# Layer 1 attention: q and k projected once per batch, and the stacks of a pair of heads filled by transfers

### What is the reference?

```python
def _L1_cond_ref(x, subject_id, weight, bias):          # y
    return jnp.einsum('bnh,boh->bno', x, weight[subject_id]) + bias[subject_id][:, None, :]

def _L1_attn_ref(x, Wq, bq, Wk, bk, Wv, bv, Wo, bo):    # x is y here
    q = (x @ Wq + bq).reshape(B, S, H, Hd).transpose(0, 2, 1, 3)
    k = (x @ Wk + bk).reshape(B, S, H, Hd).transpose(0, 2, 1, 3)
    v = (x @ Wv + bv).reshape(B, S, H, Hd).transpose(0, 2, 1, 3)
    scores = jnp.einsum('bhsd,bhtd->bhst', q, k) / jnp.sqrt(jnp.float32(Hd))
    attn = jax.nn.softmax(jnp.where(causal, scores, -inf), axis=-1)
    out = jnp.einsum('bhst,bhtd->bhsd', attn, v).transpose(0, 2, 1, 3).reshape(B, S, D)
    return out @ Wo + bo
...
x = x + _L1_attn_ref(_L1_cond_ref(x, ...), ...)
```

### What does the change do?

q and k of a batch are projected once, with plain weights (4 banks, 24 matmuls), right after the linear map of that batch. ACT and DVE add the bias and split the result into `qk_hi` and `qk_lo`, four operations each per batch. The stacks have 4 slots and are filled by 10 transfers per pair, SBUF to SBUF, from the sync queue; the shift rows move to rows 96 and 97 and the constant row of `k_st` is written once. Row scores use banks 0 to 3, the weight sums bank 4. The last group of a batch is kept after the map of the next one.

```diff
-SHIFT_ROW, SHIFT = 3 * HD, 64.0
+SHIFT_ROW, SHIFT = 6 * HD, 64.0
+STACKS = 4
...
-    wqk_hi = sb("wqk_hi", [P, 2, DC, PAIRS * P], F16)
+    wqk_hi = sb("wqk_hi", [P, 2, DC, D], F16)
...
-    q_st = sb("l1_q_st", [P, 3, S], F16)
-    k_st = sb("l1_k_st", [P, 3, 2, S], F16)
+    qk_hi = sb("qk_hi", [P, 2, DC, S], F16)
+    qk_lo = sb("qk_lo", [P, 2, DC, S], F16)
+    q_st = sb("l1_q_st", [P, STACKS, S], F16)
+    k_st = sb("l1_k_st", [P, STACKS, 2, S], F16)
...
     @block.sync
-        for i, arrived in enumerate(qk_in):
-            sp.dma_start(stage[:, piece(i)], t["wqk"][:, piece(i)]).then_inc(arrived, 16)
+        sp.dma_start(stage, t["wqk"]).then_inc(w_in, 16)
+        sp.wait_ge(cleared, 4)
+        sp.wait_ge(const_in, ALL_CONSTS)
+        for a in range(2):
+            row = SHIFT_ROW + a
+            sp.dma_start(k_st[row:row + 1, :, a, :], t["shift_row"]).then_inc(shift_rows, 16)
+        sp.wait_ge(shift_rows, 32)
...
+        def stack(b, p):
+            if p >= STACKS:
+                sp.wait_ge(pe_s, b * H + 2 * (p - STACKS) + 2)
+            elif type(b) is not int:
+                sp.wait_ge(pe_s, b * H + 2 * (p - STACKS) + 2)
+            slot, arrived = p % STACKS, stack_in[p % STACKS]
+            rows, chunk = slice((p % 4) * 2 * HD, (p % 4 + 1) * 2 * HD), p // 4
+            for n, part in enumerate((qk_hi, qk_hi, qk_lo)):
+                sp.dma_start(q_st[2 * HD * n:2 * HD * (n + 1), slot, :], part[rows, 0, chunk, :]).then_inc(arrived, 16)
+            sp.dma_start(q_st[SHIFT_ROW:SHIFT_ROW + 2, slot, :], no_shift[:, :]).then_inc(arrived, 16)
+            for a in range(2):
+                of = slice(rows.start + HD * a, rows.start + HD * a + HD)
+                for n, part in enumerate((qk_lo, qk_hi, qk_hi)):
+                    at = 2 * HD * n + HD * a
+                    sp.dma_start(k_st[at:at + HD, slot, a, :], part[of, 1, chunk, :]).then_inc(arrived, 16)
+
+        def stacks(b):
+            sp.wait_ge(qk_lo_done, (b + 1) * 2 * DC)
+            for p in range(PAIRS):
+                stack(b, p)
+
+        stacks(0)
         with sp.Fori(1, B) as b:
             sp.wait_ge(y_done, b * DC)
             load_map(b)
+            stacks(b)

     @block.tensor
-        def project(b, p, n, done):
-            at = slice(p * P, p * P + P)
-            if p >= 1:
-                pe.wait_ge(qk_done, b * 3 * PAIRS + 3 * (p - 1) + 2 * n + 1)
-            for k in range(DC):
-                pe.matmul(ps[:, n, :], wqk_hi[:, n, k, at], y_hi[:, k, :], start=(k == 0), stop=False)
-                pe.matmul(ps[:, n, :], wqk_hi[:, n, k, at], y_lo[:, k, :], start=False, stop=False)
-                pe.matmul(ps[:, n, :], wqk_lo[:, n, k, at], y_hi[:, k, :], start=False, stop=False)
-            pe.matmul(ps[:, n, :], bqk_st[:, n, at], ones2[:, :], start=False, stop=True).then_inc(done, 1)
+        def project(b):
+            pe.wait_ge(y_lo_done, b + 1)
+            for i in range(2):
+                for m in range(DC):
+                    o = ps[:, (2 * i + m + 2) % 4, :]
+                    at = slice(m * P, m * P + P)
+                    for k in range(DC):
+                        pe.matmul(o, wqk_hi[:, i, k, at], y_hi[:, k, :], start=(k == 0), stop=False)
+                        pe.matmul(o, wqk_hi[:, i, k, at], y_lo[:, k, :], start=False, stop=False)
+                        mm = pe.matmul(o, wqk_lo[:, i, k, at], y_hi[:, k, :], start=False, stop=(k == DC - 1))
+                    mm.then_inc(pe_qk, 1)
         def row_scores(b, p, a, half):
             if a == half == 0:
-                pe.wait_ge(qk_done, b * 3 * PAIRS + 3 * p + 3)
+                pe.wait_ge(stack_in[p % STACKS], (b * (PAIRS // STACKS) + p // STACKS + 1) * 16 * STACK_DMAS)
...
-                if tile >= 2:
-                    pe.wait_ge(row_max, b * 2 * NT * PAIRS + tile - 1)
-                o = ps[:, 2 + tile % 2, :]
+                if tile >= 4:
+                    pe.wait_ge(row_max, b * 2 * NT * PAIRS + tile - 3)
+                o = ps[:, tile % 4, :]
...
         def heads(b):
-            for p in range(2):
-                project(b, p, 0, pe_q)
-                project(b, p, 1, pe_k)
...
-                if stacks:
-                    project(b, p + 2, 0, pe_q)
...
-                if stacks:
-                    project(b, p + 2, 1, pe_k)
                 scores(b, 2 * p + 1)
...
             heads(b)
             linear_map(b + 1)
             weigh(b, NG - 1, PAIRS - 1)
+            project(b + 1)
             weight_sums(b)
             values(b + 1)
             spread_sums(b)
...
     @block.scalar
-        def high_parts(b, p):
-            act.wait_ge(pe_q, b * PAIRS + p + 1)
-            act.activation(q_hi[:, :], ps[:, 0, :], ACT.Copy).then_inc(qk_hi, 1)
-            act.wait_ge(pe_k, b * PAIRS + p + 1)
-            act.activation(k_hi[:, :], ps[:, 1, :], ACT.Copy).then_inc(qk_hi, 1)
+        def high_parts(b):
...
+            for n in range(2 * DC):
+                i, m = n // DC, n % DC
+                act.wait_ge(pe_qk, b * 2 * DC + n + 1)
+                act.activation(qk_hi[:, i, m, :], ps[:, (n + 2) % 4, :], ACT.Identity, bias=bqk[:, i, m:m + 1]).then_inc(qk_hi_done, 1)
...
             heads(b)
             map_out(b + 1)
+            keep_group(b, NG - 1)
+            high_parts(b + 1)

     @block.vector
-        def split_stacks(b, p):
-            dve.wait_ge(qk_hi, b * 2 * PAIRS + 2 * p + 1)
-            if p >= 3:
-                dve.wait_ge(pe_s, b * H + 2 * (p - 3) + 2)
-            dve.scalar_tensor_tensor(q_st[:, p % 3, :], q_hi[:, :], signs[:, 0:1], ps[:, 0, :], ALU.mult, ALU.add).then_inc(qk_done, 1)
...
+        def low_parts(b):
...
+            for n in range(2 * DC):
+                i, m = n // DC, n % DC
+                dve.wait_ge(qk_hi_done, b * 2 * DC + n + 1)
+                dve.scalar_tensor_tensor(qk_lo[:, i, m, :], ps[:, (n + 2) % 4, :], bqk[:, i, m:m + 1], qk_hi[:, i, m, :],
+                                         ALU.add, ALU.subtract).then_inc(qk_lo_done, 1)
...
         def heads(b):
-            split_stacks(b, 0)
-            split_stacks(b, 1)
...
-                if p + 2 < PAIRS:
-                    split_stacks(b, p + 2)
...
             heads(b)
             map_low(b + 1)
+            low_parts(b + 1)
             weight_sums(b)
```

More of the change, by code:

```diff
@@ L1561, in layer1_attention @@
     sb, sem = scope.sb, scope.sem
-    wqk_hi = sb("wqk_hi", [P, 2, DC, PAIRS * P], F16)
-    wqk_lo = sb("wqk_lo", [P, 2, DC, PAIRS * P], F16)
+    wqk_hi = sb("wqk_hi", [P, 2, DC, D], F16)
+    wqk_lo = sb("wqk_lo", [P, 2, DC, D], F16)
     wv_hi = sb("wv_hi", [P, DC, D], F16)
@@ L1567, in layer1_attention @@
     bv = sb("bv", [P, D], F32)
-    bqk_st = sb("bqk_st", [P, 2, PAIRS * P], F16)
-    ones2 = sb("ones2", [P, S], F16)
+    bqk = sb("bqk", [P, 2, DC], F32)
+    no_shift = sb("no_shift", [2, S], F16)
     w_o = sb("l1_w_o", [P, NG, D], F32)
@@ L1573, in layer1_attention @@
     sel_spread = sb("l1_sel_spread", [H, NG, P], F32)
-    signs = sb("l1_signs", [P, 3], F32)
     ident16 = sb("ident16", [P, P], F16)
@@ L1583, in layer1_attention @@
     v_ext = sb("l1_v_ext", [P, NT, H, 32], F32)
-    q_hi = sb("l1_q_hi", [P, S], F16)
-    k_hi = sb("l1_k_hi", [P, S], F16)
-    q_st = sb("l1_q_st", [P, 3, S], F16)
-    k_st = sb("l1_k_st", [P, 3, 2, S], F16)
+    qk_hi = sb("qk_hi", [P, 2, DC, S], F16)
+    qk_lo = sb("qk_lo", [P, 2, DC, S], F16)
+    q_st = sb("l1_q_st", [P, STACKS, S], F16)
+    k_st = sb("l1_k_st", [P, STACKS, 2, S], F16)
     mx = sb("l1_mx", [P, 2, NT, 2], F32)
@@ L1593, in layer1_attention @@
     flat = prob[:, :, :].rearrange("p s n -> p (s n)")
-    stage = flat[:, 0:2 * DC * PAIRS * P]
-    bqk = flat[0:2, 2 * DC * PAIRS * P:2 * (DC + 1) * PAIRS * P].rearrange("p (a n) -> p a n", a=2)
-    bqk_hi = flat[0:2, 2 * (DC + 1) * PAIRS * P:(2 * DC + 3) * PAIRS * P].bitcast(F16).rearrange("p (a n) -> p a n", a=2)
+    stage = flat[:, 0:2 * DC * D]
     w_stage = sb("n_stage", [P, 2, PIECE], F32)
@@ L1608, in layer1_attention @@
     const_in = sem("b_const_in")
-    qk_in = [sem(f"qk_in{i}") for i in range(2 * DC)]
+    w_in = sem("b_w_in")
     map_in = sem("map_in")
@@ L1620, in layer1_attention @@
     v_done = sem("b_v_done")
[L1621 to L1624, removed]
+    pe_qk = sem("b_pe_qk")
+    qk_hi_done = sem("b_qk_hi")
+    qk_lo_done = sem("b_qk_lo")
+    shift_rows = sem("shift_rows")
+    stack_in = [sem(f"stack_in{i}") for i in range(STACKS)]
     pe_row = sem("pe_row")
@@ L1643, in layer1_attention @@
     sc_ps = ps[:, 4:7, :].rearrange("p c n -> p (c n)")
-    consts = [(wv[:, :, :], "wv"), (bv[:, :], "bv"), (bqk[:, :, :], "bqk"), (ones2[:, :], "ones2"), (w_o[:, :, :], "l1_wo"),
-              (b_o[:, :], "b_o"), (sel_sum[:, :, :], "sel_sum"), (sel_spread[:, :, :], "sel_spread"), (signs[:, :], "l1_signs"),
+    consts = [(wv[:, :, :], "wv"), (bv[:, :], "bv"), (bqk[:, :, :], "bqk"), (w_o[:, :, :], "l1_wo"),
```

(113 more changed lines are left out.)

### Where does the old version spend its time?

How to read it: one execution, slowest core, us unless ns; L and a number is a source line. 1 busy time by engine, 2 the same in 40 slices (tenths; PEclk the granted TensorE clock), 3 DMA queues, 4 the chain that set the end, 5 groups by cost and what they waited for, 6 DMA issues and landing times. The chain is left out here.

```text
span 1852.1 us, 23754 instructions
## 1 busy us (share of the span) xinstructions
PE 1551.1 (84%) x8148; PEld 752.4 (41%) x8148; DVE 1087.6 (59%) x1714; ACT 814.7 (44%) x1164; POOL 530.9 (29%) x530
## 2 busy tenths in 40 slices
PE   5988879878678999955888788887888997998988
PEld 1424334343234566632433434333334443444443
DVE  4756647565376899986655646455344346345354
ACT  2824527246158978842332313224122352333453
POOL 0402505206057322205899940000123003003000
PEclk8998989888789999976999989999799998998989
DMA  7990020000045211133100000000110001010000
GB/s 250 281 28 3 20 82 14 9 0 24 0 144 167 83 50 50 44 100 130 58 18 11 6 6 0 0 0 1 64 46 1 1 1 57 0 54 4 1 12 12
DMA packets 70696, 84.74 MB, mean 46 GB/s; under 512 B 27408, under 2 KB 55768, under 8 KB 69080
## 3 DMA queue, kind: packets, MB, share of 16 engines
q1 hardware_dynamic: 65290, 68.10, 14.0%
q0 software_dynamic: 5328, 15.62, 2.4%
HBM read 54.51 MB, written 29.18 MB: 45 GB/s over the span
## 5 line engine op out<-in xcount | busy, mean ns | idle before, releaser
L1923 DVE TENSOR_REDUCE l_mx<-ps 128x1 f32<-128x128 f32 (+3 forms) x256 | 113.9, 485 | 78.5 <-PE ps L1722 78.3
L1399 DVE TENSOR_SCALAR_CACHE_REDUCE below<-mag_w,trial 128x2048 bf16<-128x2048 f32 x62 | 145.3, 2344 | 1.6 <-DVE trial L1391 0.2
L2472 DVE SCALAR_TENSOR_TENSOR c_h_lo<-ps,c_h_hi 128x512 f16<-128x512 f32 x96 | 65.4, 688 | 127.0 <-ACT c_h_hi L2370 127.0
L1322 ACT ACTIVATE rows<-mag_w,trial 128x2048 bf16<-128x2048 f32 x62 | 124.3, 2006 | 33.1 <-DVE trial L1391 31.5
L2370 ACT ACTIVATE c_h_hi<-ps 128x512 f16<-128x512 f32 x96 | 57.0, 596 | 178.8 <-PE ps L2207 178.7
L2205 PE MATMUL ps<-c_h_hi,net_hi 128*128 128x512 f16 x256 | 102.2, 399 | 32.9 <-DVE c_h_lo L2472 28.6
L1858 ACT ACTIVATE l_prob<-ps 128x1280 f32<-128x1280 f32 x64 | 79.2, 1237 | 108.6 <-PE ps L1744 108.6
L877 POOL TENSOR_TENSOR prob<-prob,causal 128x256 f32<-128x256 f32 x64 | 52.1, 815 | 225.7 <-DVE prob L721 224.2
L1721 PE MATMUL ps<-l_k_st,l_q_st 128*128 128x128 f16 (+3 forms) x256 | 71.8, 319 | 50.7 <-DVE l_k_st L1917 32.3
L2630 POOL TENSOR_TENSOR type_hi<-type_stage,zero 128x4096 f16<-128x4096 f32 x4 | 28.1, 7012 | 297.2 <-DMA type_stage<-in_type_wo 244.7
L2206 PE MATMUL ps<-c_h_lo,net_hi 128*128 128x512 f16 x256 | 101.9, 398 | 0.0
(11 more groups left out here) (438 smaller groups left out, 4213.7 us busy)
## 6 DMA issues: line engine op xcount, KB each, us to landing
slots<-rows SPq DMA_DIRECT2D x1, 17280.0 KB, 69.0
w_first<-in_experts SPq DMA_DIRECT2D x48, 256.0 KB, 3.7
x_row<-slots SPq DMA_DIRECT2D x39, 128.5 KB, 2.0
w_hi<-routed_out SPq DMA_DIRECT2D x8, 512.0 KB, 8.4
type_stage<-in_type_wi SPq DMA_DIRECT2D x4, 1024.0 KB, 4.8
type_stage<-in_type_wo SPq DMA_DIRECT2D x4, 1024.0 KB, 6.8
prob<-in_l_up SPq DMA_DIRECT2D x1, 2304.0 KB, 9.2
mag_w<-in_f_w SPq DMA_DIRECT2D x2, 1024.0 KB
```

What stands on the lines that cost most here:

```text
L1322: act.activation(marks, mag[2][:, :], ACT.Sign, bias=trial[:, 2 + i:3 + i].bitcast(F32), scale=-1.0, accum_out=count[:, 2 + i:3 + i]).then ...
L1399: dve.tensor_scalar(below[:, :], values[:, :], limit, 0.0, ALU.is_lt, ALU.add, accum_out=into).then_inc(counted, 1)
L1923: dve.tensor_reduce(mx[:, p % 2, qt, a:a + 1], ps[:, 2 + tile % 2, 0:qt * P + P], AX, ALU.max).then_inc(row_max, 1)
L2472: dve.scalar_tensor_tensor(h_lo[:, q % 4, :], ps[:, q % 4, :], 0.0, h_hi[:, q % 4, :], ALU.max, ALU.subtract).then_inc(h_lo_done, 1)
```

### What were the times without the change?

| what | before |
|---|---|
| time, median of 3 runs (lowest to highest) | 1858.0 us (1848.12 to 1858.47) |
| the profiled execution: own time, span | 1854.0 us, 1852.1 us |
| PE, DVE, ACT, POOL busy, share of the span | 84%, 59%, 44%, 29% |
| granted TensorE clock, mean of the span | 0.91 |
| busy in 876 to 960 us (pairs of batch 0): PE, DVE, ACT | 66.95, 49.56, 28.97 us |
| layer 1 attention: first constant issued, last output product | 843.5 us, 1322.4 us |
| queue of the sync engine: packets, MB | 65290, 68.10 |

### Faster or slower?

The kernel now needs 5.3% less time.

| | before | after |
|---|---|---|
| time, median | 1856.32 us | 1756.79 us (1756.3 to 1757.82) |
| ratio after/before (95% interval) | | 0.947 (0.944 to 0.950) |
| span of the profiled execution | 1852.1 us | 1754.7 us |
| layer 1 attention, first constant issued to end of the last residual | 480.7 us | 389.0 us |
| of it: first to last scaled maxima of a batch (7 steps), four batches | 267.2 us | 181.0 us |

The kernel is 99.5 us faster. In the profiled executions the stage that was changed gives 91.7 of the 97.4 us. The other 5.7 lie in stages whose code is the same, before it 2.7 and behind it 3.0. Over the eight profiled executions of this study the stages behind it vary by 10 us and the start of the stage by 9, so those 5.7 us are put down to no cause.

What follows compares the result with a forecast made beforehand. The order of work inside a pair of heads in layer 1 was taken to set the time. Terms 104 + 21 - 19 - 2 gave 104 us, of which 100 was taken: 1758 us predicted, range 1725 to 1800.

Steps and rivals of the forecast that it cites:

- the sum had 104: Whole kernel: 104 from pairs in four batches, plus 21 openings, minus 19 added work, minus 2 batch 0; 100 taken.
- both costs: Layer 1 pair loop: two projections in PE's queue, some 1.5 us each, and DVE's splits, 2.2 us a pair, go.
- Four banks for two: Layer 1 row scores: the change gives them four banks for two; no separate saving stated.
- 24 to 28 us saved per batch: Layer 1 pairs: eight at 6.5 to 7.5 us make 56 to 60 for the 84; about 104 in four batches.
- the one distance looked up, 11.16: Layer 1, kernel before: 11.16 us from a pair's first scores product to that of the next.
- 21 us and more saved, 19 added: Three batches: 7 us openings go, 21 and a little more; compact matmuls 5.2 and wait about 1 added, 19.
- Batch 0 about 2 us later: Start of batch 0: its first stack waits for transfers, so it starts about 2 us later.
- 4.8 us of the sync queue per pair, hidden: Sync queue: ten transfers at 0.43 us and a gap, 4.8 us in all, under the 7 us pair.
- The rival of the forecast: Stack transfers follow each other at 2.0 us landing time, 20 us a pair, kernel about 2040; slower by over 1%: 0.07.

### Why was the prediction right, and where its sum was off?

The forecast was 1758 us, range 1725 to 1800, and the kernel took 1756.8. The direction and the mechanism hold. That the total came within 1.2 us is luck: the changed stage gave 91.7 us where the sum had 104, rounded down to 100 without a reason given, and some 6 us more came from stages that the change doesn't touch, whose time varies by 9 to 10 us between executions.

**Main cause.** Inside a pair of heads, q and k were projected by PE (14 matmuls) and split by DVE (2.2 us), in part while the other engine waited: PE's row scores waited 32.3 us in all for a finished stack of k. Taking both out, with four banks for two, shortened the distance from one pair's scaled maxima to the next from 9.54 to 6.46 us; 28 such steps give 86.2 of the 91.7 us. In the kernel before, with the projections cut to one matmul of seven the 28 steps fell by 21.4 us, with the splits cut to 16 columns by 23.7, with both by 68.1. Each cut alone leaves the other cost on the path: with short projections DVE still finished the split of k 1.68 us after the shift was ready, and only then added it. The forecast named both costs and took them out together, so their overlap did it no harm; added up from the two single cuts, they would give 45.

**Four banks for two.** The forecast counted these in its estimate of the new pair without a price. The changed kernel with two banks took 1766.1 us for 1756.8, and 12.6 us more in the 28 steps, so 73.6 of the 86.2 us come without the further banks.

**The step that failed: 24 to 28 us saved per batch.** It set eight pairs at 6.5 to 7.5 us, which it added up to 56 to 60 us (they make 52 to 60), against the whole stretch of 84 us from the first maximum of batch 0 to the last value product. The new step, 6.46 us, came just under its lower end. The old one was taken too long: 84 us over eight is 10.5, and the one distance looked up, 11.16, was that of a step with a value product and projections. Steps without a value product took 8.2 to 9.2 us, mostly 8.8, the last of a batch, which has a value product and no projections, 9.6 to 9.7, and the mean was 9.54. The stretch also held the first maxima and the last pair's scores, some 12 us behind the last scaled maxima, which hardly change; in the kernel after the same stretch takes 63.5 us and not 56 to 60. So the pairs gave 86 us and not 104. The steps of batch 2 before, starts of the scaled maxima:

```profile
1117.79 0.18 DVE L1929 TENSOR_SCALAR mx_rows<-l_mx 128x8 f16<-128x8 f32 x1
1126.56 0.18 DVE L1929 TENSOR_SCALAR mx_rows<-l_mx 128x8 f16<-128x8 f32 x1
1137.73 0.18 DVE L1929 TENSOR_SCALAR mx_rows<-l_mx 128x8 f16<-128x8 f32 x1
1146.50 0.19 DVE L1929 TENSOR_SCALAR mx_rows<-l_mx 128x8 f16<-128x8 f32 x1
```

and after:

```profile
1069.20 0.18 DVE L1955 TENSOR_SCALAR mx_rows<-l_mx 128x8 f16<-128x8 f32 x1
1074.66 0.30 DVE L1955 TENSOR_SCALAR mx_rows<-l_mx 128x8 f16<-128x8 f32 x1
1081.97 0.17 DVE L1955 TENSOR_SCALAR mx_rows<-l_mx 128x8 f16<-128x8 f32 x1
1087.50 0.17 DVE L1955 TENSOR_SCALAR mx_rows<-l_mx 128x8 f16<-128x8 f32 x1
```

Steps of 8.77, 11.17, 8.77 before, 5.46, 7.31, 5.53 after: 3.2 to 3.3 us off a step without a value product, 3.9 off one with it.

**Between the batches: 21 us and more saved, 19 added.** The opening projections and the waits behind them fell from 12.6 to 3.2 us each time, 28 in three. The tail from the last scaled maxima to the end of the residual grew by 9.4, 7.7 and 7.1 us, 24 in three, where 6.3 each were forecast. The compact projection takes 5.2 us and its wait for the low half of y 1.3, as forecast. What was missed is the granted clock: the products that spread the sums and make the output, which the change leaves alone, took 3.2, 2.9 and 3.1 us longer, since more of them ran at 1.2 GHz. Net 4 us, forecast 2 and a little.

**Batch 0 about 2 us later.** It wasn't: from the first constant to the first scaled maxima 36.8 us before, 36.3 after. The wait of 8.55 us for the first stack takes the place of projections and splits.

**Transfers: 4.8 us of the sync queue per pair, hidden.** They are hidden in batches 1 to 3, but the queue needs 6.3 us, from issue distances of 0.63 us where the constants of this stage showed 0.48. Against the pair's 6.46 us that leaves 0.2 us in hand. In batch 0 the first stack is waited for 8.55 us, and three later ones 0.6 to 1.8 us each; in the later batches the queue starts about 22 us ahead of the first row score (944.5 to 966.0 in batch 1), and no stack is waited for. With 5 transfers a pair in place of 10 the kernel took 1750.1 us and lost three of its four waits. With 15 it took 1830.4 us, and three pairs in a row came at the queue's 9.4 us. The rival of the forecast, transfers that follow each other at a landing time of 2 us, is out: the ten transfers of the first stack were issued and landed between 863.57 and the first row score at 873.14, in 9.6 us and not 20. The Trainium skill, "DMA: Bandwidth & Descriptors", section "Rules for kernel authors", advises to issue a transfer early and wait for it late, so that the fixed cost overlaps with compute; the trace agrees for batches 1 to 3, which wait for none, and in batch 0, where nothing was issued early, PE waits 11.7 us in all.

### What carries over to other kernels?

When two engines take turns in a loop, remove the costs of both before judging either: here the cut on PE saved 21 us alone, the cut on DVE 24, and both together 68. Take the old length of a step from several neighbouring steps of every kind, at the same mark in each, and not by dividing a stretch that has a start and an end of its own. Before work is moved to a queue, multiply its issue distance by the number of transfers a step and hold it against the new, shorter step; here 6.3 us against 6.5 just passes, 9.4 doesn't.

### What did the runs show of the hardware?

The granted TensorE clock fell to half at the end of a batch in both kernels, in batches 0 to 2 for longer after the change than before. Windows of the kernel after, end of batch 0; the second number is the time that PE was busy, the third from the end the granted clock.

```profile
937.50:943.00 5.50, 5.48 (x25) 2.38 (x26) 2.16 (x3) 2.14 (x4) 5.50 (x4) 1.00 0.00 1
943.00:947.00 4.00, 4.00 (x14) 1.18 (x13) 1.39 (x3) 1.89 (x2) 3.84 (x4) 1.00 0.07 18
947.00:950.00 3.00, 2.21 (x21) 1.74 (x19) 3.00 (x2) 0.00 (x0) 2.84 (x4) 1.00 0.10 25
950.00:953.00 3.00, 3.00 (x6) 1.45 (x7) 2.31 (x4) 0.00 (x0) 2.84 (x3) 0.79 0.15 38
953.00:956.00 3.00, 2.38 (x3) 0.33 (x1) 1.27 (x2) 0.00 (x0) 2.56 (x4) 0.50 0.11 28
956.00:959.00 3.00, 2.84 (x4) 1.29 (x5) 0.10 (x1) 0.00 (x0) 2.82 (x4) 0.50 0.41 121
959.00:962.00 3.00, 3.00 (x5) 1.23 (x4) 0.00 (x0) 0.00 (x0) 3.00 (x3) 0.50 0.12 30
962.00:965.00 3.00, 3.00 (x8) 1.34 (x7) 0.75 (x1) 0.00 (x0) 2.92 (x3) 1.00 0.13 33
```

In the kernel after, PE is busy without a break at the full 2.4 GHz from the compact projection on to a pause of 0.8 us in 947 to 950; about 10 us of 1.2 GHz follow, from about 951.7 to 962, in the products that spread the sums and make the output. Over spread and output the clock averages 0.70 in each of the first three batches, against 0.88 before. In batch 0 the two products took 5.4 and 10.0 us for 3.7 and 8.5.

The compact projection, which stands ahead of them now, isn't needed for the longer fall. The last batch has none in either kernel, and there the products took as long before the change as after it (timelines, before and then after):

```profile
1307.21 5.26 PE L1802 MATMUL ps<-l_den,l_sel_spread 16*128 16x512 f32 x8 [3.44 <-DVE l_den L1950]
1313.25 10.19 PE L1808 MATMUL ps<-l_att,l_w_o 128*128 128x512 f32 x16 [0.78 <-DVE l_att L1955]
```

```profile
1212.87 5.55 PE L1829 MATMUL ps<-l_den,l_sel_spread 16*128 16x512 f32 x8 [3.44 <-DVE l_den L1972]
1219.20 9.90 PE L1835 MATMUL ps<-l_att,l_w_o 128*128 128x512 f32 x16 [0.78 <-DVE l_att L1977]
```

And it doesn't come every time with the change. Together the two products of batches 0, 1 and 2 took 12.2, 12.5 and 12.3 us in the kernel before and 15.4 each in the kernel after, but 13.8, 12.5 and 13.8 in the changed kernel with two banks, and the same three in the one with 5 transfers. With the splits cut short in the kernel before, they took 15.5 us in batch 1. So what makes the fall longer stays open, and so does whether the 3 us a batch belong to the change or to this execution.

The distance of issues in one queue isn't a constant. It is 0.47 to 0.48 us for most constants of this stage, and mostly 0.55 to 0.65 for the transfers inside the on-chip memory, 0.63 on average. A transfer of 2 rows (`no_shift`, busy for 0.60 us) costs the queue as much as one of 32.
